# A new order of TensorE's products in the steps of a conditioned attention layer

## The edit

The order of TensorE's instructions is rewritten. In steps that are not late, the products with v come in pairs: tiles 0 and 1 at the end of quarter 1, with the product with ones for the group before right behind them, and tiles 2 and 3 inside quarter 3, before the last third of k's projection. Parts of the v, q and k projections (5, 5 and 8 of their 12 products) stand between the scores by key and the scores by query, the rest behind these. The output projection is done in one piece in quarter 1. In late steps one product with v follows each quarter's scores, and `scores_by_query` is used for whole tiles there too; the maxima by halves and the fifth buffer of exponentials are gone. VectorE's and GpSimd's orders follow. `transpose_x` always uses SA.

```diff
-    def late(g):
-        return group(g) and g > NT - 6
+    def late(s):
+        return s > NT - 7
+    PROBS_RING = (0, 1, 3, 2)
+    def probs_buffer(g, t):
+        return PROBS_RING[(PROBS_RING.index(t) + g) % TT]
...
+            def project_part(n, j, bank, first, last):
+                x_hi, x_lo = x_buffers(n)
+                cols = slice(j * D, (j + 1) * D)
+                for m in range(first, last):
+                    k, (x, w) = m % DT, ((x_hi, wqkv_hi), (x_lo, wqkv_hi), (x_hi, wqkv_lo))[m // DT]
+                    mm = pe.matmul(bank, x[:, k, :], w[:, k, cols], start=(m == 0), stop=(m == 3 * DT - 1))
+                if last == 3 * DT:
+                    mm.then_inc((q_done, k_done, v_done)[j], 1)
...
                 scores_by_key(s, 0)
-                if s > 0:
+                if late(s - 1):
                     weigh_values(s - 1, 3)
...
-                    begin_projection(s + 4, 2, Y[:], 2)
-                if late(s + 1):
-                    scores_by_query_half(s + 1, 0, 0)
-                elif group(s + 1):
+                begun = 5 if s > 0 and not late(s - 1) else 0
+                if begun:
+                    project_part(s + 4, 2, Y[:], 0, begun)
+                if group(s + 1):
                     scores_by_query(s + 1, 0)
                 if s > 0 and tile(s + 4):
-                    project(s + 4, 2, Y[:], 2)
+                    project_part(s + 4, 2, Y[:], begun, 12)
+                elif group(s + 1) and n >= 0:
+                    pe.wait_ge(o_low, n + 1)
+                    pe.wait_ge(sum_ln, s - 1)
+                    project_out(n, Y[:], 0, 6)
+                if s == LAST:
+                    pe.wait_ge(o_low, NT - TT)
+                    pe.wait_ge(y_gated, NT - TT - 1)
+                    project_out(NT - TT - 1, Y[:], 0, 12)

                 scores_by_key(s, 1)
-                weigh_values(s, 0)
...
-                    project_out(n, Y[:], 0, 2)
...
-                    scores_by_query(s + 1, 1)
...
-                    project_out(n, Y[:], 2, 4)
-                if tile(s + 6):
-                    transpose_x(s + 6)
-                if n >= 0:
-                    project_out(n, Y[:], 4, 12)
+                if late(s):
+                    weigh_values(s, 0)
+                    if group(s + 1):
+                        scores_by_query(s + 1, 1)
+                        if tile(s + 4):
...
+                            project_out(n, Y[:], 0, 12)
+                        else:
+                            project_out(n, Y[:], 6, 12)
+                    else:
+                        add_last_sums(0)
+                        pe.wait_ge(y_gated, NT - TT)
+                        add_over_keys(s - 1)
+                else:
+                    if n >= 0:
...
+                        project_out(n, Y[:], 0, 12)
+                        transpose_x(s + 6)
+                        scores_by_query(s + 1, 1)
+                    else:
+                        scores_by_query(s + 1, 1)
+                        transpose_x(s + 6)
+                    weigh_values(s, 0)
+                    weigh_values(s, 1)
+                    if s > 0:
...
+                        add_over_keys(s - 1)

                 scores_by_key(s, 2)
-                    add_over_keys(s - 1)
-                weigh_values(s, 1)
...
-                    scores_by_query(s + 1, 2)
...
-                    project(s + 6, 0, Y[:])
+                if late(s):
+                    weigh_values(s, 1)
+                    if group(s + 1):
+                        scores_by_query(s + 1, 2)
                         pe.wait_ge(y_gated, n + 1)
+                        add_over_keys(s - 1)
...
+                else:
...
+                    pe.wait_ge(h_hi, s + 7)
+                    pe.wait_ge(h_lo, s + 7)
+                    project_part(s + 6, 0, Y[:], 0, 5)
+                    scores_by_query(s + 1, 2)
+                    project_part(s + 6, 0, Y[:], 5, 12)

                 scores_by_key(s, 3)
-                weigh_values(s, 2)
...
-                    begin_projection(s + 6, 1, Y[:], 1)
...
-                    scores_by_query(s + 1, 3)
...
-                    project(s + 6, 1, Y[:], 1)
+                if late(s):
+                    weigh_values(s, 2)
+                    if group(s + 1):
+                        scores_by_query(s + 1, 3)
...
+                else:
                     pe.wait_ge(raw_out, raw_count(s + 6, 0))
+                    project_part(s + 6, 1, Y[:], 0, 8)
                     scores_by_query(s + 1, 3)
+                    weigh_values(s, 2)
+                    weigh_values(s, 3)
+                    project_part(s + 6, 1, Y[:], 8, 12)
...
 ScalarE
+                if s > 0 and (s == LAST or not late(s)):
+                    log_sums(s - 1, Y[:])
                 key_exponentials(s, 2, 0)
-                if s > 0:
+                key_exponentials(s, 2, 1)
+                if late(s) and s < LAST:
                     log_sums(s - 1, Y[:])
-                key_exponentials(s, 2, 1)
...
 VectorE
+                if s - 5 >= 0 and not late(s):
+                    apply_gate(s - 5, Y[:], gated[:])
...
+                if group(s + 1):
+                    maximum(s + 1, 1, 0)
                 if tile(s + 6):
                     x_low(s + 6)
-                if s - 5 >= 0:
-                    apply_gate(s - 5 if s < LAST else NT - TT - 1, Y[:], gated[:])
+                if group(s + 1):
+                    maximum(s + 1, 1, 1)
...
 GpSimd
                 add_keys(s, 1)
+                if s - 5 >= 0 and not late(s):
+                    add_residual(s - 5)
...
                 add_keys(s, 3)
-                if s - 5 >= 0:
-                    add_residual(s - 5)
```

More of the change, by code:

```diff
@@ L220, in tile_out @@
             return oT[:, n % TT, :, :] if (n // TT) % 2 else oT[:, :, n % TT, :]
[L222 to L225, removed]
         def head_rows(i):
@@ L344, in transpose_x, with project @@
                     pe.wait_ge(h_lo, n)
-                if FT <= n < FT + 5:
-                    pe.wait_ge(v_out, n - 1)
-                elif n >= FT:
+                if n >= FT:
                     pe.wait_ge(s_exp, 2 * (TT * (n - FT) + 1) + 2)
                 for k in range(DT):
-                    mm = pe.transpose(x_bank(n)[:, k * P:(k + 1) * P], x_rows(n)[:, k * P:(k + 1) * P], ident[:])
+                    mm = pe.transpose(SA[:, 1, k * P:(k + 1) * P], x_rows(n)[:, k * P:(k + 1) * P], ident[:])
                 mm.then_inc(xT_done, 1)
[L353 to L360, removed]
+            def project_part(n, j, bank, first, last):
                 x_hi, x_lo = x_buffers(n)
                 cols = slice(j * D, (j + 1) * D)
+                for m in range(first, last):
[3 more added lines that the diff above has]
+                    mm.then_inc((q_done, k_done, v_done)[j], 1)
+            def project(n, j, bank):
                 pe.wait_ge(h_hi, n + 1)
@@ L365, in project @@
                     pe.wait_ge(w_high[j], 1)
-                for k in range(begun, DT):
-                    pe.matmul(bank, x_hi[:, k, :], wqkv_hi[:, k, cols], start=(k == 0), stop=False)
+                project_part(n, j, bank, 0, DT)
                 pe.wait_ge(h_lo, n + 1)
-                for k in range(DT):
-                    pe.matmul(bank, x_lo[:, k, :], wqkv_hi[:, k, cols], start=False, stop=False)
+                project_part(n, j, bank, DT, 2 * DT)
                 if n < 2:
                     pe.wait_ge(w_low[j], 1)
-                for k in range(DT):
-                    mm = pe.matmul(bank, x_hi[:, k, :], wqkv_lo[:, k, cols], start=False, stop=(k == DT - 1))
-                mm.then_inc((q_done, k_done, v_done)[j], 1)
+                project_part(n, j, bank, 2 * DT, 3 * DT)
             def project_out(n, bank, first, last):
@@ L420, in scores_by_query @@
                 mm.then_inc(qm_done, 1)
[L422 to L431, removed]
             def transpose_c(g):
@@ L451, in scores_by_key @@
                     pe.wait_ge(s_exp, 2 * n)
-                if t == 0 or (group(g + 1) and not late(g + 1)):
+                if t == 0 or group(g + 1):
                     pe.wait_ge(max_out, 2 * (n + TT - 1) + 1)
-                if t == 2 and g >= 5 and tile(g + 6):
+                if t == 2 and tile(g + 6):
                     pe.wait_ge(h_hi, g + 7)
@@ L481, in weigh_values @@
                     mm = pe.matmul(O[head_rows(i), :], vals[:, b % 2, t, E * h:E * (h + 1)],
-                                   key_probs(g, t)[:, i, :],
+                                   probs[:, probs_buffer(g, t), i, :],
                                    start=(t == 0), stop=(t == TT - 1), skip_group_check=True)
@@ L486, in add_over_keys @@
             def add_over_keys(g):
-                if late(g):
+                if g < LAST - 1:
+                    pe.wait_ge(keys_summed, g + 1)
+                else:
                     pe.wait_ge(first_added, 16 * (g + 1))
```

(166 more changed lines are left out.)

18 lines of the change are left out of this document (removed).

## The computation

```python
h = layernorm(x)
shift, scale, gate = split(silu(time) @ mod_w + mod_b, 3)
h = h * (scale + 1.0) + shift
q, k, v = heads(h @ w_qkv)
q = apply_rope(layernorm(q, q_norm_w), position)
k = apply_rope(layernorm(k, k_norm_w), position)
attn = softmax(einsum('bhqe,bhke->bhqk', q, k) / sqrt(e))
o = merge(einsum('bhqk,bhke->bhqe', attn, v))
x = x + o @ w_out * gate
```

## Baseline

| what | value |
|---|---|
| time, median of 3 (lowest to highest) | 1730.7 us (1730.56 to 1736.18) |
| profiled execution: its own time | 1735.34 us |
| profiled execution: span | 1733.5 us |
| mean granted TensorE clock | 0.988 of full speed |
| TensorE matmuls busy | 1660.1 us (96%), 11870 instructions |
| VectorE busy | 1178.0 us (68%) |
| ScalarE busy | 996.9 us (58%) |
| GpSimd busy | 949.5 us (55%) |
| chain that ended last, by engine | PE 82%, DVE 12%, issue 3%, DMA 1%, ACT 1%, POOL 1% |

### One profiled run, no edit

The page is one execution under the profiler, slowest core; times in us unless marked ns, Lnnn a source line. Parts: engine busy times, 40 slices in busy tenths (PEclk is TensorE's granted clock), DMA queues, the critical chain, the costliest instruction groups (busy, mean ns, idle before and its releaser), DMA issues.

```text
span 1733.5 us, 31073 instructions
## 1 busy us (share of the span) xinstructions
PE 1660.1 (96%) x11870; PEld 955.4 (55%) x11870; DVE 1178.0 (68%) x1541; ACT 996.9 (58%) x1484; POOL 949.5 (55%) x766
## 2 busy tenths in 40 slices
PE   5979999999999999999999999999999999999887
PEld 2745555555555555555555555555555555554434
DVE  8767766676776677666677667667666767765552
ACT  3446666556656655656655665565665566565542
POOL 0535656656565665665665656566566565655322
PEclk9989999999999999999999999999999999999999
DMA  6035454555555555555555454554645546454543
GB/s 214 26 68 110 112 117 107 129 122 122 122 116 125 119 123 124 114 122 128 123 116 135 105 133 116 119 132 106 146 108 116 134 104 140 110 113 107 116 104 110
DMA packets 55417, 204.26 MB, mean 118 GB/s; under 512 B 6872, under 2 KB 6872, under 8 KB 39144
## 3 DMA queue, kind: packets, MB, share of 16 engines
q0 software_dynamic: 18144, 132.13, 38.5%
q1 hardware_dynamic: 37128, 70.14, 12.2%
HBM read 53.25 MB, written 16.88 MB: 40 GB/s over the span
## 4 chain that ended last, share of the span: by engine, by line
PE 82%; DVE 12%; issue 3%; DMA 1%; ACT 1%; POOL 1%; SPq 0%; DVEq 0%; POOLq 0%; ACTq 0%
PE O L481 13%; PE SA L462 12%; PE Y L374 9%; PE Y L370 9%; PE Y L367 9%; DVE cst L1088 6%; PE SM L419 6%; PE Y L496 4%; PE Y L358 4%; PE MB L402 3%; PE Y L380 3%; PE SA L466 2%; DVE hT_lo L1071 2%; PE SM L462 1%; PE SA L440 1%
## 5 line engine op out<-in xcount | busy, mean ns | idle before, releaser
L1088 DVE TENSOR_REDUCE cst<-SM 128x2 fp32r<-128x1024 f32 x236 | 289.4, 1226 | 321.9 <-PE MB L419 321.9
L1334 POOL TENSOR_TENSOR probs<-probs 128x2048 f32<-128x2048 f32 x59 | 271.3, 4599 | 253.4 <-DMA probs<-probs 253.4
L844 ACT ACTIVATE probs<-SM 128x1024 f32<-128x1024 f32 x253 | 259.3, 1025 | 243.6 <-PE SM L466 236.8
L1307 POOL TENSOR_TENSOR pair_part<-rows,rope_pair 128x256 f32<-128x256 f32 x128 | 120.0, 938 | 318.4 <-DVE rows L1065 317.5
L1088 DVE TENSOR_REDUCE cst<-MB 128x2 fp32r<-128x1024 f32 x236 | 287.1, 1216 | 0.0
L481 PE MATMUL O<-probs,vals 128*32 128x512 f32 x2024 | 271.5, 608 | 0.0
L846 ACT ACTIVATE probs<-SA 128x1024 f32<-128x1024 f32 x253 | 257.9, 1019 | 0.0
L741 ACT ACTIVATE rows<-Y 128x512 f32<-128x512 f32 x121 | 72.5, 599 | 232.9 <-PE Y L374 232.9
L370 PE MATMUL Y<-wqkv_hi,hT_lo 128*128 128x512 f32 x716 | 194.3, 393 | 0.4 <-DVE hT_lo L1071 0.4
L374 PE MATMUL Y<-wqkv_lo,hT_hi 128*128 128x512 f32 x716 | 193.2, 391 | 0.0
L1077 DVE SCALAR_TENSOR_TENSOR qk_lo<-MB,pass_w,qk_hi 128x512 fp32r<-128x512 f32 x128 | 90.5, 747 | 131.2 <-ACT qk_hi L777 131.1
(11 more groups left out here) (236 smaller groups left out, 3573.2 us busy)
## 6 DMA issues: line engine op xcount, KB each, us to landing
probs<-probs POOLq DMA_DIRECT2D x123, 1024.0 KB, 7.7
xin<-in_x_dram SPq DMA_DIRECT2D x62, 256.0 KB, 7.5
xres<-in_x_dram SPq DMA_DIRECT2D x60, 256.0 KB, 2.6
out_dram<-xres SPq DMA_DIRECT2D x60, 256.0 KB, 5.4
shift_scale<-mod_rows SPq DMA_DIRECT2D x15, 512.0 KB, 3.8
gate<-mod_rows SPq DMA_DIRECT2D x16, 256.0 KB, 5.9
rows<-in_L_cond_mod_w_dram SPq DMA_DIRECT2D x2, 1024.0 KB, 8.9
probs<-in_L_cond_w_qkv_dram SPq DMA_DIRECT2D x2, 1024.0 KB, 13.2
```

The source lines that it names most:

```text
L844: act.activation(a[:, 2:4, :], SM[:], ACT.Exp).then_inc(s_exp, 1)
L1088: dve.tensor_reduce(heads[:, 2 * half:2 * half + 2, 0], bank[:], AX.X, ALU.max, negate=True).then_inc(max_out, 1)
L1307: pool.tensor_tensor(pair_part[:].rearrange("p h (i two) -> p h i two", two=2), swapped, rope_pair[:, t, j, :].rearrange("p (i two) -> p i ...
L1334: pool.tensor_tensor(total, total, part, ALU.add).then_inc(keys_summed, 1)
```

## Expected

The prediction took TensorE to bound the steady steps. Its terms summed as 1731 - 26 + 6 - 8 + 3 = 1706 us, with a range of 1694 to 1723 us.

## Timing with the edit

The kernel now needs 1.6% less time.

The changed kernel takes 1703.5 us (median of 4, 1703.24 to 1705.75) against 1731.5 us of the kernel before, run beside it: a ratio of 0.9836, 95% interval 0.9819 to 0.9853, or 28 us less. 1706 us, within 1694 to 1723 us, was forecast.

A forecast was written before the change was run, and what follows sets the result against it.

The forecast's parts named there:

- the number of starts: Steady steps: starts of runs of 32-column products fall from four to two, taking away 2 x 0.14 = 0.28 us a step.
- the wait of 0.2 us for the low half of x: Steady steps, ahead of the third quarter's scores: waited for a whole score product later, so the 0.2 us goes.
- 26 us were forecast: Steady steps: fewer starts and the vanished wait together save about 0.5 us a step over some 53 full steps.
- The other starts: Other changes of kind in a step: as many as before, one fewer in the output projection, one more in q's.
- The remaining terms: Outside the steady steps: +6 us in steps 0 to 4, -8 us in the last steps, +3 us in the last step.
- +6 us for steps 0 to 4: First quarter's maxima product, right behind the scores, waits about 1.2 us for an exponential where a product with v stood.
- -8 us: Last steps: two banks for the maxima make a step about 21 instead of 23 us, -8 us in four steps.
- +3 us: Last step: the output projection, which waits for GpSimd, now stands ahead of the second scores, costing 3 us.
- The way to a slower kernel: VectorE's maxima reductions 0.3 us late in each of three quarters: step 0.4 us longer, kernel about 1750 us.

## Review

### Why the prediction was right, and where its terms were off

The gain has two causes of about the same size: fewer starts of a shape of product, and a wait for VectorE that is gone. The first, the number of starts, was forecast rightly. Each time that TensorE goes from one shape of product to another (scores with 32 rows, products with v of 32 columns, full products of 128 by 128), the first ones of the new shape take longer: eight products of 32 columns take 1.00 us behind scores and 0.86 us behind their own kind, and a run of full products takes about 0.2 us more for its start. The change leaves two starts of 32-column products a step where there were four. The forecast was 0.28 us a step; the pieces of the two chains show 4.85 us of such products before and 4.56 after, and with one of the pairs undone in the changed kernel a step grew from 25.02 to 25.17 us and the kernel from 1703.5 to 1713.1 us. With one more start of each of two kinds and no work added, a step took 25.33 us and the kernel 1724.4 us, 20.9 us more; 16.3 us of that are the 53 full steps. The Trainium skill (TensorEngine Tiling (Array Packing), Key Properties) states: "Changing tiling mode (not just tile) drains the TensorE". By that rule, a 32-column product behind another of its kind drains nothing, and one behind scores does: the trace agrees, with 0.86 and 1.00 us.

The second cause, the wait of 0.2 us for the low half of x in every steady step, was forecast as well, a little too small. In the kernel before, with only VectorE's order changed so that the low half of x and the gate come ahead of the second half of the maxima, a step went from 25.5 to 25.25 us and the kernel to 0.9906 of its time (0.9882 to 0.9931), some 16 us. By its trace the full steps gave 16.0 us, the first five gave 3.1 and the last ones took 2.9 back. With the low half of x alone moved ahead, the wait came back one product later, at the products with ones, and the kernel gained 0.2% (ratio 0.9963 to 1.0).

Each cause makes about half of the steady gain: 0.53 us a step over 53 steps, 28.2 us by the traces, of which 17.3 are busy time of TensorE and 10.9 its idle time; 26 us were forecast. The other starts were forecast to stay as many as before, and that held: the output projection in one piece saves 0.22 us, q's projection in two costs 0.20 us.

The remaining terms were off, and in part cancelled: together they were put at +1 us, and the traces give -4.1. That the forecast of 1706 us came within 3 us of 1703.5 is in part luck. Taken by itself, +6 us for steps 0 to 4 was a wait of 1.2 us for an exponential behind the scores. That wait came (4.9 us in four times in steps 1 to 4, and 1.6 us before the transposes of x), but the forecast set nothing against it: the kernel before had waited 6.1 us in the same four steps, for maxima, for exponentials and ahead of the ones. Measured: +1.4 us for steps 0 to 4.

For the last steps, -8 us was forecast from taking the maxima in two banks; steps 58 to 62 measured -5.5 us. A late step was put at about 21 instead of 23 us; they took 24.1 us on average before and 23.0 after. The mechanism as put is refuted: the kernel before with two banks in its last steps, and all else in its order, took 0.9999 of its time. The scores by key waited 1.4 us for maxima in eight places. By the traces it is the new order, which puts half of the output projection or the ones between the scores by query and the next scores by key, that shortens these waits to 0.4 us. The forecast also left out that these steps lose 24 products with ones, three times eight at 0.86 us, or 2.6 us of TensorE's work; the kernel with two banks lost them as well and took 1.2 us less in these steps. The late order without the two banks was not run, and these five steps, with the same code, differ by 3 us between profiles (120.3 us at a granted clock of 0.93, 123.2 at 0.90), so the split of the 5.5 us stays open.

For the end, +3 us was forecast because the output projection, which waits for GpSimd, now stands ahead of the second scores. The last stretch took 41.3 us in both kernels. The wait for GpSimd grew from 2.1 to 3.5 us, but it took the place of one of 1.1 us for an exponential, so TensorE's waits there grew by 0.3 us only. Before and after:

```profile
PE Y L380 <- POOL o_lo L1345: 2.1, 1, 2.1
PE SA L462 <- ACT probs L846: 1.1, 1, 1.1
```

```profile
PE Y L357 <- POOL o_lo L1298: 3.5, 1, 3.5
```

The way to a slower kernel, VectorE late by 0.3 us in three quarters of a step, did not occur in the changed order. It is real in another: with the pairs and none of VectorE's new order, the wait for the low half of x grew to 0.9 us a step and the kernel took 1.0168 of its time (1.0143 to 1.0194), although its starts of 32-column products were as few. There three products less stood between the scores by query and the next scores by key, to hide VectorE's two reductions and the low half of x. The changed kernel has the pairs without that wait, and in it the low half of x comes ahead of the second reduction; the pairs with that one thing changed in VectorE's order were not run, so that this is enough is argued and not shown.

### What to carry to other kernels

Where TensorE is 96% busy, its busy time can still fall: count how often it changes from one shape of product to another in a step, take the price of a start from two pieces of the chain (the same product behind its own kind and behind another), and move products of a kind together. Then look at what the moved products had been hiding. A product taken from behind a reduction leaves a wait that can be larger than the starts saved, so look at the vector engine's order with it: what TensorE needs first goes ahead of what it needs later, and all of what it needs, as a wait that is removed alone can come back at the next product.

### What was not expected of the hardware

The price of a start was almost the same in every step: one more gave 0.15 us a step over 53 steps, two more of different kinds 0.31 us. In the last steps, the granted clock of TensorE fell in some places where it had been idle just before. In the kernel before with two banks in its last steps, the transposes of the maxima behind a wait of 2.46 us took 0.54 us, and the scores behind them 0.79 us where they take 0.50 in steady steps, at a granted clock of 0.61 from 1620.5 to 1624 us:

```profile
1618.85 0.54 PE L443 MATMUL SA<-ident_r,cst 128*128 128x128 f32 x4 [2.46 <-DVE cst L1091]
...
1620.53 0.79 PE L465 MATMUL SA<-qk_hi 32*128 32x512 f32 x2
```

Such a wait of 2.5 us stands ahead of the transposes in four of its last steps; the clock fell behind three of them, and behind the fourth, at 1641.8 us, it stayed at 1.00. What decides that is open.

By stretches of the kernel before (us, PE busy and instructions, granted clock, DMA share, GB/s), the clock is at full speed (2.4 GHz) in the steady steps; it is at 0.80 of it, a mean of stretches at 1.2 and at 2.4 GHz, in the slowest of the last ones, which took 26.15 us where the one behind it took 23.14:

```profile
1100.00:1500.00 400.00, 396.85 (x2891) 1.00 0.54 123
...
1643.00:1669.00 26.00, 22.34 (x152) 0.80 0.47 102
```
